# Attention to experts on eight cores: two banks for the gated products of the first step, table loads ahead of waits, one attention slot per expert unit

## The chip, the cores and the metric

The kernel runs on the 8 cores of one Trainium2 chip. Each core works on its own 16 of the 128 images with its own copy of the weights, and no core talks to another. A core has the engines TensorE (PE in the profile), VectorE (DVE), ScalarE (ACT), GpSimd (POOL) and SyncE (SP), which here only issues DMAs. Every engine executes its own instructions strictly in the order in which they were written; engines wait for each other through semaphores. The metric is the device time of the slowest core, in microseconds (us).

## The reference, cut to what matters

Three layers follow each other on a [128, 256, 64] token array: a tokenizer that pools 4x4 patches with attention, a linear attention, and a causal attention with a mixture of 8 experts. The change lies where the last attention hands over to the experts:

```python
x = x + y @ wo.T                                   # the end of the causal attention
flat = _rmsnorm(x, ln2_w).reshape(-1, Cx)
probs = jax.nn.softmax(flat @ router_w.T, axis=-1)
tp, ti = jax.lax.top_k(probs, TOPK)                # TOPK = 2 of NE = 8
tp = tp / (jnp.sum(tp, axis=-1, keepdims=True) + 1e-09)
weights = jnp.sum(tp[..., None] * jax.nn.one_hot(ti, NE, dtype=flat.dtype), axis=1)
out = jnp.zeros_like(flat)
for e in range(NE):                                # w1, w3: 170 x 64, w2: 64 x 170
    hh = jax.nn.silu(flat @ w1[e].T) * (flat @ w3[e].T)
    out = out + weights[:, e:e + 1] * (hh @ w2[e].T)
return x + out.reshape(Bx, Tx, Cx)
```

The kernel computes all 8 experts for all tokens and multiplies by the gate, zero for the 6 that were not chosen.

## The kernel before

**Stages.** A core's 16 images are 4 groups of 4 images. The stages are a (tokenizer), b (linear attention), c (causal attention and router) and d (experts). Each is written as one generator per engine, which yields at the end of each slot. `first_schedule` interleaves the slots of a and b, `second_schedule` those of b, c and d, and the same list of letters sets the order on every engine. Nothing is reordered later.

**Causal attention.** A step of stage c has 12 slots, one per block of scores of a group (3 parts x 4 heads). Work of the two steps after a group is written into the slots of later steps: the last transposed probabilities and their values, the output projection `use_wo` (L1649 in the profile), the sum `add_attention` (tile c_x1), `x_squares`, `roots`, the transposition of the normalised rows (`use_ft`, L1579) and its copy `copy_ft`, then the router: `use_router` (L1585), `router_logits` (tile c_rl), `router_shift` (c_rmx, c_rls), `router_exp` (c_re), `router_probs`, `router_greater` and `router_equal` (c_gt, c_eq), `router_rank` and so on to the gates (c_gt_rows), which pass through DRAM (`gate_lines`) and come back broadcast into `d_gate_slots`. "Slot 4.3" below is slot 3 of the c step that has number 4. There is no group 4, so the c steps 4 to 6 hold only what is left of groups 2 and 3.

**Experts.** Stage d has 8 steps of 512 tokens (half a group each) and each step has 11 units: 3 with the tails of the experts' 170 hidden rows, and 8 with 128 rows of one expert each. A unit n of step t is this chain:

- PE, `hidden`: one matmul into a bank of pH1 (L2165) and one into a bank for the gated factor (L2166). The trace shows each as two matmuls of 64x512. It signals `hidden_mm`.
- ACT, `silu` (L2122): SiLU of the first bank.
- DVE, `product` (L2223): SiLU times the second bank, into one of 12 tiles (d_hidden, d_more_hidden). It signals `hh_ready`, and with this the bank of the gated factor is free.
- POOL, `gate_tail` (L2091) for the 3 tail units; for the others POOL multiplied the tokens by the gate ahead (`gate_tokens`, L2100).
- PE, `down` (L2184), four units together, behind units 3, 7, 11 and so on of the running count.

`freed_by` says which product the PE has to await before it writes the next unit. `own` chooses among three banks per factor from step 1 on. In step 0 the other stage still holds most banks: the first factor alternates between banks 0 and 1 (`n % 2`), and `third` gives the gated factor bank 5 alone as long as n <= `ALONE` = 4, then banks 5 and 7. From unit 5 on PE therefore waits for attention's `x1_ready` once, because bank 7 held the output projection. Bank 4 is still used by attention for transposed probabilities (pPT, odd blocks), bank 6 for the router's logits; step 1's first unit waits for `rl_ready` of the last group for it.

**The order around the hand-over.** After the c slots up to 4.2, 11 empty d slots come (step -1), then unit 0 of step 0, slots 4.3 and 4.4, unit 1, slots 4.5 and 4.6, unit 2, slot 4.7, unit 3, slot 4.8 and so on, one c slot behind each unit.

Of the kernel before, what the change touches and what calls it, by code (L numbers as in the profile page):

```python
# [820 lines left out]
def linear_attention_phase(nc, functions, sem, banks, tile, weights, tokens, h1, h2):  # L821
# [107 lines left out]
    def scalar(act):  # L929
# [47 lines left out]
        def roots(t, u):  # L977
            if has(t):
                act.wait_ge(S["v1_ready"], t + 1)
                wait(act, "rstd_ready", t)  # L980
                functions.load(Functions.ROOT)
                nc.scalar.activation(SD1[:], V1[:], ACT.Sqrt, bias=eps[:]).then_inc(S["sd1_ready"], 1)
            if has(t - 2):
                act.wait_ge(S["nqm_ready"], t - 1)
                wait(act, "rq_ready", t - 2)
                functions.load(Functions.ROOT)
                nc.scalar.activation(SDQ[:], NQM[u % 2][:], ACT.Sqrt).then_inc(S["sdq_ready"], 1)
                act.wait_ge(S["nkm_ready"], t - 1)
                wait(act, "rk_ready", t - 2)
                functions.load(Functions.ROOT)  # L990
                nc.scalar.activation(SDK[:], NKM[:], ACT.Sqrt).then_inc(S["sdk_ready"], 1)
# [216 lines left out]
def causal_attention_phase(nc, functions, ctx, sem, banks, wpack, cpack, H2, before, flat_loaded):  # L1208
# [179 lines left out]
    def scalar(act):  # L1388
# [22 lines left out]
        def roots(t):  # L1411
            if has(t + 2):
                act.wait_ge(S["rv_ready"], t + 3)
                wait(act, "u_ready", t + 2)
                functions.load(Functions.ROOT)
                nc.scalar.activation(RS[:], RV[:], ACT.Sqrt).then_inc(S["rs_ready"], 1)
                act.wait_ge(S["mu2_ready"], t + 3)
                wait(act, "rr_ready", t + 2)
                functions.load(Functions.ROOT)
                nc.scalar.activation(SDM[:], MU2[:], ACT.Sqrt, bias=eps_rms[:]).then_inc(S["sdm_ready"], 1)  # L1420
            if has(t - 1):
                act.wait_ge(S["s3_ready"], t)
                wait(act, "r2_ready", t - 1)
                functions.load(Functions.ROOT)
                nc.scalar.activation(SDX[:], S3[:], ACT.Sqrt, bias=eps_rms[:], scale=1.0 / 64).then_inc(S["sdx_ready"], 1)
# [44 lines left out]
        def router_exp(t):  # L1470
            act.wait_ge(S["rls_ready"], t + 1)
            wait(act, "rp_ready", t)
            functions.load(Functions.LOGARITHM_EXPONENTIAL)
# [500 lines left out]
def experts_phase(nc, functions, sem, banks, tiles, hidden, h1, wpack, gate_lines, mixed, attention, f_loaded, out_stored, out):  # L1974
# [10 lines left out]
    pH1, pH3 = [banks[0], banks[1], banks[3]], [banks[5], banks[7], banks[6]]  # L1985
    pY = [banks[2], banks[4]]
# [9 lines left out]
    ALONE = 4  # L1996
# [14 lines left out]
    def third(t, n):  # L2011

        return 0 if t == 0 and n <= ALONE else own(t, n)

    def freed_by(t, n):

        g = UNITS * t + n
        return g if t == 0 and n <= ALONE else g - 1 if t == 0 or g == UNITS + 1 else g - 2

# [95 lines left out]
    def scalar(act):  # L2115
        def silu(t, u, n):

            k = (UNITS * u + n) % 2
            act.wait_ge(S["hidden_mm"], UNITS * t + (n + 1))
            wait(act, "hh_ready", UNITS * t + (n - 1))  # L2120
            functions.load(Functions.SILU)
# [20 lines left out]
    def tensor(pe):  # L2142
        def hidden(t, u, n):
# [7 lines left out]
            if t == 0 and n == ALONE + 1:  # L2151
# [14 lines left out]
            last = nc.tensor.matmul(pH3[third(t, n)][:], wsb[up_rows, cols], gated[up_rows, :], start=True, stop=True)  # L2166
            last.then_inc(S["hidden_mm"], 1)

        def down(t, n):
# [4 lines left out]
            if t == 1 and n == 0:  # L2174
                pe.wait_ge(attention.signals["pts_odd_ready"], 6 * GROUPS)
# [36 lines left out]
    def vector(dve):  # L2212
# [5 lines left out]
        def product(t, u, n):  # L2218
# [4 lines left out]
            nc.vector.tensor_tensor(HG[(UNITS * t + n) % RING][:], SG[g % 2][:], pH3[third(t, n)][:], ALU.mult).then_inc(S["hh_ready"], 1)  # L2223
# [155 lines left out]
def second_schedule():  # L2379
# [4 lines left out]
    parts += ["c"] * 2 + ["b"] + ["c"] * (c_slots - 2) + ["d"] + ["c"] * (3 * c_slots - 6 + 9) + ["d"] * d_units  # L2384
    rest = ["c"] * (3 * c_slots - 3)
    for n in range(6 * d_units):
        take = 2 if n < 2 else 1
# [127 lines left out]
```

## Time and profile before

| | us |
|---|---|
| median of 3 runs | 559.57 (558.80 to 560.59) |
| the profiled execution | 560.53 |
| span of its slowest core (core 3), from first to last instruction | 558.7 |
| spans of the other cores | 553.4 to 558.3 |
| PE busy in that span | 475.4 (85%) |
| DVE, ACT, POOL busy | 384.3, 294.2, 275.6 |

The span is 1.8 us shorter than the execution's own time. The rows further down are of core 3. In a row of the timeline stand the start, the duration, the engine, the line and what is written from what, then the number of merged instructions, and in brackets how long the engine had been idle and who released it. PEclk is the granted clock of TensorE, where 1.00 is 2.4 GHz and 0.50 is 1.2 GHz.

### The profile page before, as it was taken

To read this page: it belongs to the slowest core of one execution; us is meant where nothing else is said; L and a number is where in the kernel's file an instruction comes from. 1 tells how busy PE (TensorE), PEld (TensorE's weight loads), DVE (VectorE), ACT (ScalarE), POOL (GpSimd) and SP (SyncE) were. 2 spreads that over 40 slices of the span, in tenths; PEclk is the share of its full clock that TensorE was granted. 3 is DMA by queue.
4 is the path that set the end of the run, shared out by engine and by line. 5 is a ranking of instruction groups with operands and counts; after the bars stand their busy time and mean duration, and the time that the engine had idled before them with its cause. 6 is when DMAs were issued, how large, how long until landed. Compare 5 with 4: busy or idle time off the path is not lost. (4 is left out here: it accounts for less than half of the span.)

```text
span 558.7 us, 11269 instructions; the slowest of 8 cores (553.4 to 558.7 us)
## 1 busy us (share of the span) xinstructions
PE 475.4 (85%) x4076; PEld 283.9 (51%) x4076; DVE 384.3 (69%) x728; ACT 294.2 (53%) x692; POOL 275.6 (49%) x255
## 2 busy tenths in 40 slices
PE   1789999999989677865997999998758889999997
PEld 1344555555444335643866778776423334444443
DVE  2555899999999695887487595976455575545453
ACT  3366666756643434742467576586634434444342
POOL 0047677568221223783345364656454464666551
PEclk9999999999999795857699999999876999999999
DMA  8980042140000002001201011039200627767600
GB/s 226 337 279 2 2 152 80 74 152 1 3 1 2 1 2 82 11 0 39 77 19 22 2 39 39 23 69 202 42 0 0 126 44 134 145 152 144 125 19 21
DMA packets 17943, 40.39 MB, mean 72 GB/s; under 512 B 6880, under 2 KB 7136, under 8 KB 16864
## 3 DMA queue, kind: packets, MB, share of 16 engines
q1 hardware_dynamic: 17888, 39.67, 28.1%
q8 instruction: 33, 0.54, 0.4%
q14 instruction: 22, 0.18, 0.1%
HBM read 34.29 MB, written 1.18 MB: 63 GB/s over the span
## 5 line engine op out<-in xcount | busy, mean ns | idle before, releaser
L2165 PE MATMUL bank<-h,d_wsb 64*128 64x512 f32 x176 | 91.6, 646 | 14.5 <-DVE d_hidden L2223 10.7
L2122 ACT ACTIVATE d_silu<-bank 128x512 f32<-128x512 f32 x88 | 52.3, 597 | 79.5 <-PE bank L2166 70.8
L1323 POOL TENSOR_TENSOR c_pr<-c_pr,c_rsum 128x512 f32<-128x512 f32 x48 | 50.3, 1049 | 61.3 <-DVE c_rsum L1764 61.0
L1436 ACT ACTIVATE c_pr<-bank,c_mx 128x128 f32<-128x128 f32 (+1 forms) x128 | 52.5, 428 | 44.5 <-DVE c_mx L1757 44.4
L2166 PE MATMUL bank<-d_gate_slots,d_wsb 64*128 64x512 f32 x128 | 67.4, 647 | 0.0
L2223 DVE TENSOR_TENSOR d_more_hidden<-d_silu,bank 128x512 f32<-128x512 f32 x56 | 38.2, 685 | 35.7 <-ACT d_silu L2122 35.3
L407 ACT ACTIVATE a_wbc<-bank 128x512 f32<-128x512 f32 x64 | 34.7, 594 | 40.6 <-PE bank L576 40.6
L2165 PEld LDWEIGHTS bank<-h,d_wsb 64*128 64x128 f32 x176 | 30.5, 195 | 49.2 <-DVE d_hidden L2223 20.6
L650 DVE TENSOR_TENSOR a_prod<-bank,a_q 128x512 f32<-128x512 f32 x64 | 43.8, 685 | 13.9 <-PE bank L554 13.3
L1757 DVE TENSOR_REDUCE c_mx<-bank 128x2 f32<-128x512 f32 (+1 forms) x48 | 32.5, 681 | 22.7 <-PE bank L1537 14.2
L2100 POOL TENSOR_TENSOR d_gate_slots<-h,d_gate_slots 128x512 f32<-128x512 f32 x32 | 40.9, 1290 | 10.9 <-DMA d_gate_slots<-gate_lines 10.9
L658 DVE TENSOR_TENSOR a_vw<-bank,a_wbc 128x512 f32<-128x512 f32 x64 | 43.3, 676 | 3.4 <-PE bank L558 2.5
L2223 DVE TENSOR_TENSOR d_hidden<-d_silu,bank 128x512 f32<-128x512 f32 x32 | 21.9, 686 | 31.7 <-ACT d_silu L2122 31.7
L666 DVE TENSOR_REDUCE a_ag<-a_vw 128x32 f32<-128x512 f32 x64 | 43.2, 676 | 0.0
L2091 POOL TENSOR_TENSOR d_more_hidden<-d_more_hidden,d_gate_slots 128x512 f32<-128x512 f32 x18 | 22.7, 1275 | 41.0 <-DVE d_more_hidden L2223 40.9
L576 PE MATMUL bank<-a_wt,a_csb 64*64 64x512 f32 x256 | 42.4, 600 | 0.0
L1551 PE MATMUL bank<-c_csb,c_pr 128*128 128x128 f32 x192 | 30.2, 281 | 9.8 <-ACT c_pts L1444 4.6
L558 PE MATMUL bank<-a_x,a_w_value 64*64 64x256 f32 x256 | 33.6, 390 | 1.4 <-DVE a_vw L658 1.4
L554 PE MATMUL bank<-a_x,a_w_key 64*64 64x256 f32 x256 | 32.1, 379 | 2.7 <-DVE a_vw L658 2.7
L1537 PE MATMUL bank<-c_kr,c_qh 128*128 128x256 f32 x128 | 32.8, 379 | 0.0
L558 PE MATMUL bank<-a_early,a_w_value 64*64 64x256 f32 x256 | 32.6, 382 | 0.0
L273 POOL TENSOR_TENSOR a_ls<-a_lg,a_mx 128x512 f32<-128x512 f32 x8 | 8.5, 1058 | 48.8 <-DVE a_mx L682 48.8
(240 smaller groups left out, 1175.8 us busy)
## 6 DMA issues: line engine op xcount, KB each, us to landing
a_x<-in_x SPq DMA_DIRECT2D x4, 2048.0 KB, 13.2
d_gate_slots<-gate_lines SPq DMA_DIRECT2D x16, 512.0 KB, 8.9
a_early<-in_x SPq DMA_DIRECT2D x3, 2048.0 KB, 27.7
d_gate_slots<-gate_lines SPq DMA_DIRECT2D x16, 252.0 KB
a_early<-in_x SPq DMA_DIRECT2D x4, 512.0 KB, 10.4
c_qh<-c_qc SPq DMA_DIRECT2D x16, 128.0 KB, 2.3
h<-c_ft SPq DMA_DIRECT2D x16, 128.0 KB, 2.7
d_gate_slots<-gate_lines SPq DMA_DIRECT2D x8, 168.0 KB
```

Source lines behind the costliest of these rows:

```text
L558: last_v = nc.tensor.matmul(pV[j % 2][out_rows, o], w_value[rows, out_rows], patch_row(X[tv % BUFFERS][rows], 2 * g + r), start=True, stop ...
L576: last = nc.tensor.matmul(dst[out_rows, :], csb[rows, a:a + 64], WT[t % 2][rows, :], start=True, stop=True)
L650: nc.vector.tensor_tensor(by_patch(products_of(CHUNKS * t + p)), by_patch(pK[p % 2][:]), over_pixels(Q[t % 2][:, 32 * p:32 * p + 32]), ALU ...
L658: nc.vector.tensor_tensor(VW[j % 2][:], pV[j % 2][:], WBC[j % 4][:], ALU.mult).then_inc(S["vw_ready"], 1)
L666: nc.vector.tensor_reduce(AG[t % 2][:, 32 * g:32 * g + 32], by_patch(VW[j % 2][:]), AX.X, ALU.add).then_inc(S["ag_ready"], 1)
L1323: nc.gpsimd.tensor_tensor(p, p, each(RSUM[n % 4][:, 0:segments], 512 // segments), ALU.mult).then_inc(S["probs_ready"], 1)
L1436: last = nc.scalar.activation(PR[n % 4][:, o], pS[n % 3][:, o], ACT.Exp, bias=MX[n % 3][:, b:b + 1], accum_out=SUM[n % 4][:, b:b + 1])
L2100: nc.gpsimd.tensor_tensor(gates, F2[u][:], gates, ALU.mult).then_inc(S["xg_ready"], 1)
L2122: nc.scalar.activation(SG[k][:], pH1[own(t, n)][:], ACT.Silu).then_inc(S["silu_ready"], 1)
L2165: nc.tensor.matmul(pH1[own(t, n)][:], wsb[gate_rows, cols], F2[u][gate_rows, :], start=True, stop=True)
L2166: last = nc.tensor.matmul(pH3[third(t, n)][:], wsb[up_rows, cols], gated[up_rows, :], start=True, stop=True)
L2223: nc.vector.tensor_tensor(HG[(UNITS * t + n) % RING][:], SG[g % 2][:], pH3[third(t, n)][:], ALU.mult).then_inc(S["hh_ready"], 1)
```

## The change

It has three parts.

1. **Two banks in step 0.** `third` now gives banks 5 and 4 in turn for the whole of step 0 (`first_pH3`), `ALONE` is gone, and `freed_by` makes unit n of step 0 wait for the product of unit n - 2 instead of n - 1. Since bank 4 was attention's, unit 1 waits for all copies of odd blocks (`pts_odd_ready`). Bank 7 is now first used by unit 2 of step 1, which waits for `x1_ready`. Bank 4 is also the output bank of step 1, so the first `down` of step 1 waits for `hh_ready` of all 11 units of step 0.
2. **Table loads ahead of waits.** In `roots` of stages b and c, in `router_exp` and in `silu` the load is written ahead of the waits of its activation.
3. **One attention slot per unit.** Slots 4.3 and 4.4 now stand ahead of unit 0; units 0 and 1 follow each other without a slot between them; from unit 1 on one c slot follows each unit. Unit 2 and all later ones have one c slot fewer ahead of them than before, unit 0 has two more. The last c slot stands behind unit 9 of step 2 instead of unit 8. No computation is added or removed except table loads: there were 18, there are 16.

```diff
         def roots(t, u):
+            if has(t) or has(t - 2):
+                functions.load(Functions.ROOT)
             if has(t):
                 act.wait_ge(S["v1_ready"], t + 1)
                 wait(act, "rstd_ready", t)
-                functions.load(Functions.ROOT)
                 nc.scalar.activation(SD1[:], V1[:], ACT.Sqrt, bias=eps[:]).then_inc(S["sd1_ready"], 1)
...
         def router_exp(t):
+            functions.load(Functions.LOGARITHM_EXPONENTIAL)
             act.wait_ge(S["rls_ready"], t + 1)
             wait(act, "rp_ready", t)
-            functions.load(Functions.LOGARITHM_EXPONENTIAL)
...
+    first_pH3 = [banks[5], banks[4]]
...
-    ALONE = 4
...
     def third(t, n):
-        return 0 if t == 0 and n <= ALONE else own(t, n)
+        return first_pH3[n % 2] if t == 0 else pH3[own(t, n)]
     def freed_by(t, n):
         g = UNITS * t + n
-        return g if t == 0 and n <= ALONE else g - 1 if t == 0 or g == UNITS + 1 else g - 2
+        return g - 1 if t == 0 or g == UNITS + 1 else g - 2
...
+            functions.load(Functions.SILU)
             act.wait_ge(S["hidden_mm"], UNITS * t + (n + 1))
             wait(act, "hh_ready", UNITS * t + (n - 1))
-            functions.load(Functions.SILU)
...
-            if t == 0 and n == ALONE + 1:
+            if t == 0 and n == 1:
+                pe.wait_ge(attention.signals["pts_odd_ready"], 6 * GROUPS)
+            if t == 1 and n == 2:
                 pe.wait_ge(attention.signals["x1_ready"], GROUPS)
...
             if t == 1 and n == 0:
-                pe.wait_ge(attention.signals["pts_odd_ready"], 6 * GROUPS)
+                pe.wait_ge(S["hh_ready"], UNITS)
...
-    parts += ["c"] * 2 + ["b"] + ["c"] * (c_slots - 2) + ["d"] + ["c"] * (3 * c_slots - 6 + 9) + ["d"] * d_units
-    rest = ["c"] * (3 * c_slots - 3)
+    parts += ["c"] * 2 + ["b"] + ["c"] * (c_slots - 2) + ["d"] + ["c"] * (3 * c_slots + 5) + ["d"] * d_units
+    rest = ["c"] * (3 * c_slots - 5)
     for n in range(6 * d_units):
-        take = 2 if n < 2 else 1
+        take = 1 if n > 0 else 0
```

The diff shifts the line numbers of the kernel by 1 or 2 up to line 2162; from the product on they agree.

How the order moves on ScalarE at the hand-over: from the last copy of probabilities (c_pts7) to the sum's squares. Before:

```order
L1444 ACTIVATE c_pts7<-bank4 128x512
L75 ACT_TABLE_LOAD
L2122 ACTIVATE d_silu0<-bank0 128x512
L1449 ACTIVATE c_yt1<-bank3 128x512
L75 ACT_TABLE_LOAD
L1474 ACTIVATE c_re<-c_rls 128x64
L75 ACT_TABLE_LOAD
L2122 ACTIVATE d_silu1<-bank1 128x512
L2122 ACTIVATE d_silu0<-bank0 128x512
L1460 ACTIVATE c_xsq<-c_x1 128x512
```

And after:

```order
L1442 ACTIVATE c_pts7<-bank4 128x512
L1447 ACTIVATE c_yt1<-bank3 128x512
L1472 ACTIVATE c_re<-c_rls 128x64
L75 ACT_TABLE_LOAD
L2120 ACTIVATE d_silu0<-bank0 128x512
L2120 ACTIVATE d_silu1<-bank1 128x512
L2120 ACTIVATE d_silu0<-bank0 128x512
L2120 ACTIVATE d_silu1<-bank1 128x512
L1458 ACTIVATE c_xsq<-c_x1 128x512
```

The copy of the attention's values and the router's Exp now stand ahead of the first SiLU, and one table load is left of three.

On TensorE at the same place, where L1573 is the last block of attention's values, L1649 (after: L1647) the output projection and L2165/L2166 one expert unit. Before:

```order
L1551 MATMUL bank<-c_csb,c_pr 128x128 x4
L2165 MATMUL bank<-h,d_wsb 128x512
L2166 MATMUL bank<-h,d_wsb 128x512
L1573 MATMUL bank<-c_pts,c_vt 32x128 x16
L2165 MATMUL bank<-h,d_wsb 128x512
L2166 MATMUL bank<-h,d_wsb 128x512
L1649 MATMUL bank<-c_wsb,c_yt 128x64 x8
```

And after:

```order
L1571 MATMUL bank<-c_pts,c_vt 32x128 x16
L2165 MATMUL bank<-h,d_wsb 128x512
L2166 MATMUL bank<-h,d_wsb 128x512
L2165 MATMUL bank<-h,d_wsb 128x512
L2166 MATMUL bank<-h,d_wsb 128x512
L1647 MATMUL bank<-c_wsb,c_yt 128x64 x8
```

The values' matmuls move ahead of unit 0, and units 0 and 1 stand side by side.

On VectorE from the router's logits on (L2223 is an expert unit's product). Before:

```order
L1825 COPY c_rl<-bank6 128x64
L2223 TENSOR_TENSOR d_hidden0<-d_silu0,bank5 128x512
L1829 TENSOR_REDUCE c_rmx<-c_rl 128x8
L1832 TENSOR_TENSOR c_rls<-c_rl,c_rmx 128x64
L2223 TENSOR_TENSOR d_hidden1<-d_silu1,bank5 128x512
L1836 TENSOR_REDUCE c_rz<-c_re 128x8
L1839 RECIPROCAL c_rrz<-c_rz 128x8
L1842 TENSOR_TENSOR c_rp<-c_re,c_rrz 128x64
L1777 TENSOR_TENSOR c_x1<-c_u_3,bank7 128x512
L1856 TENSOR_TENSOR c_gt<-c_rp 128x512
L1860 TENSOR_TENSOR c_eq<-c_rp 128x512
L2223 TENSOR_TENSOR d_hidden2<-d_silu0,bank5 128x512
```

And after:

```order
L1827 TENSOR_REDUCE c_rmx<-c_rl 128x8
L1830 TENSOR_TENSOR c_rls<-c_rl,c_rmx 128x64
L2223 TENSOR_TENSOR d_hidden0<-d_silu0,bank5 128x512
L2223 TENSOR_TENSOR d_hidden1<-d_silu1,bank4 128x512
L1834 TENSOR_REDUCE c_rz<-c_re 128x8
L1837 RECIPROCAL c_rrz<-c_rz 128x8
L1840 TENSOR_TENSOR c_rp<-c_re,c_rrz 128x64
L2223 TENSOR_TENSOR d_hidden2<-d_silu0,bank5 128x512
L1775 TENSOR_TENSOR c_x1<-c_u_3,bank7 128x512
L1854 TENSOR_TENSOR c_gt<-c_rp 128x512
L1858 TENSOR_TENSOR c_eq<-c_rp 128x512
L2223 TENSOR_TENSOR d_hidden3<-d_silu1,bank4 128x512
```

The router's shift moves ahead of the first product, the product of unit 2 ahead of attention's sum and the two comparisons, and the products alternate between banks 5 and 4.

## Rows read from the trace of the kernel before

**Rows 1.** Windows: stretch, length, each engine's busy us (x instructions), PEclk, DMA share, GB/s.

```profile
411.00:424.00 13.00, 7.94 (x16) 2.20 (x16) 6.62 (x10) 5.28 (x8) 9.13 (x7) 0.50 0.00 0
...
424.00:435.00 11.00, 10.08 (x48) 4.59 (x48) 7.71 (x15) 3.55 (x7) 3.48 (x3) 0.82 0.00 0
...
460.00:475.00 15.00, 15.00 (x83) 6.46 (x82) 7.37 (x12) 6.83 (x12) 7.62 (x7) 1.00 0.72 135
```

**Rows 2.** Timeline of the hand-over: start, duration, engine, line, tiles, [idle before <-releaser].

```profile
400.71 0.60 ACT L1444 ACTIVATE c_pts<-bank 128x512 f32<-128x512 f32 x1 [1.15 <-PE bank L1551]
...
402.61 1.72 PE L1573 MATMUL bank<-c_pts,c_vt 128*32 128x128 f32 x32
...
402.72 1.28 ACT L75 ACT_TABLE_LOAD   x1 [1.41 <-PE bank L2166]
...
404.01 0.60 ACT L2122 ACTIVATE d_silu<-bank 128x512 f32<-128x512 f32 x1
...
404.64 0.69 DVE L2223 TENSOR_TENSOR d_hidden<-d_silu,bank 128x512 f32<-128x512 f32 x1 [4.19 <-ACT d_silu L2122]
...
405.38 0.69 PE L2165 MATMUL bank<-h,d_wsb 64*128 64x512 f32 x1 [1.05 <-DVE d_hidden L2223]
...
406.78 1.28 ACT L75 ACT_TABLE_LOAD   x1 [1.68 <-DVE c_rls L1832]
...
408.35 1.28 ACT L75 ACT_TABLE_LOAD   x1
```

**Rows 3.** Timeline, units 1 to 3 of step 0.

```profile
411.01 1.22 PE L2165 MATMUL bank<-h,d_wsb 64*128 64x512 f32 x1 [2.58 <-DVE d_hidden L2223]
...
412.31 0.68 DVE L1777 TENSOR_TENSOR c_x<-c_u,bank 128x512 f32<-128x512 f32 x1
...
413.14 0.60 ACT L2122 ACTIVATE d_silu<-bank 128x512 f32<-128x512 f32 x1 [2.90 <-PE bank L2166]
...
414.00 1.75 DVE L1860 TENSOR_TENSOR c_eq<-c_rp 128x512 f32<-128x512 f32 x1
...
415.67 0.67 DVE L2223 TENSOR_TENSOR d_hidden<-d_silu,bank 128x512 f32<-128x512 f32 x1
...
416.26 0.67 DVE L1782 TENSOR_REDUCE c_s<-c_xsq 128x8 f32<-128x512 f32 x1
```

**Rows 4.** Windows of one microsecond around the clock's return.

```profile
403.00:404.00 1.00, 1.00 (x28) 0.92 (x23) 0.00 (x0) 1.00 (x1) 0.00 (x0) 0.51 0.00 0
...
404.00:405.00 1.00, 0.33 (x12) 0.06 (x4) 0.36 (x1) 0.99 (x2) 0.00 (x0) 1.00 0.00 0
```

**Rows 5.** Lines on PE in step 0: busy us, mean ns, idle before.

```profile
L1649 PE MATMUL bank<-c_wsb,c_yt 128*128 128x64 f32 x16 | 2.0, 278 | 0.0
```

**Rows 6.** Timeline, end of step 0 and start of step 1.

```profile
422.01 1.28 ACT L75 ACT_TABLE_LOAD   x1 [1.28 <-PE bank L2166]
...
428.84 1.95 PE L2184 MATMUL bank<-d_hidden,d_wsb 128*64 128x256 f32 x16
...
429.45 0.68 ACT L1468 ACTIVATE c_ft<-bank,c_wsb 128x512 f32<-128x512 f32 x1
...
430.72 0.69 PE L2165 MATMUL bank<-h,d_wsb 64*128 64x512 f32 x1
...
431.77 1.07 PE L1585 MATMUL bank<-c_wsb,c_ft 128*128 128x16 f32 x8
...
431.89 0.60 ACT L2122 ACTIVATE d_silu<-bank 128x512 f32<-128x512 f32 x1 [1.76 <-PE bank L2166]
...
435.18 0.22 DVE L1825 COPY c_rl<-bank 128x64 f32<-128x64 f32 x1
...
435.55 0.66 PE L2165 MATMUL bank<-h,d_wsb 64*128 64x512 f32 x1 [0.79 <-DVE c_rl L1825]
```

**Rows 7.** Timeline, unit 0 of step 2.

```profile
456.24 0.59 PE L2165 MATMUL bank<-h,d_wsb 64*128 64x512 f32 x1
```

**Rows 8.** Timeline, first Sqrt of stage b: table load, activation, reciprocal.

```profile
184.89 1.28 ACT L75 ACT_TABLE_LOAD   x1 [1.22 <-DVE b_v L1118]
...
186.51 0.20 DVE L1148 RECIPROCAL b_rstd<-b_sd 128x8 f32<-128x8 f32 x1 [0.43 <-ACT b_sd L982]
```

More of the change, by code:

```diff
@@ L985, in roots @@
                 wait(act, "rq_ready", t - 2)
-                functions.load(Functions.ROOT)
                 nc.scalar.activation(SDQ[:], NQM[u % 2][:], ACT.Sqrt).then_inc(S["sdq_ready"], 1)
@@ L989, in roots @@
                 wait(act, "rk_ready", t - 2)
-                functions.load(Functions.ROOT)
                 nc.scalar.activation(SDK[:], NKM[:], ACT.Sqrt).then_inc(S["sdk_ready"], 1)
@@ L1411, in roots @@
         def roots(t):
+            if has(t + 2) or has(t - 1):
+                functions.load(Functions.ROOT)
             if has(t + 2):
@@ L1414, in roots @@
                 wait(act, "u_ready", t + 2)
-                functions.load(Functions.ROOT)
                 nc.scalar.activation(RS[:], RV[:], ACT.Sqrt).then_inc(S["rs_ready"], 1)
@@ L1418, in roots @@
                 wait(act, "rr_ready", t + 2)
-                functions.load(Functions.ROOT)
                 nc.scalar.activation(SDM[:], MU2[:], ACT.Sqrt, bias=eps_rms[:]).then_inc(S["sdm_ready"], 1)
@@ L1423, in roots @@
                 wait(act, "r2_ready", t - 1)
-                functions.load(Functions.ROOT)
                 nc.scalar.activation(SDX[:], S3[:], ACT.Sqrt, bias=eps_rms[:], scale=1.0 / 64).then_inc(S["sdx_ready"], 1)
@@ L2165, in hidden @@
             nc.tensor.matmul(pH1[own(t, n)][:], wsb[gate_rows, cols], F2[u][gate_rows, :], start=True, stop=True)
-            last = nc.tensor.matmul(pH3[third(t, n)][:], wsb[up_rows, cols], gated[up_rows, :], start=True, stop=True)
+            last = nc.tensor.matmul(third(t, n)[:], wsb[up_rows, cols], gated[up_rows, :], start=True, stop=True)
             last.then_inc(S["hidden_mm"], 1)
@@ L2222, in product @@
             wait(dve, "w2_mm", UNITS * t + n - RING + 1)
-            nc.vector.tensor_tensor(HG[(UNITS * t + n) % RING][:], SG[g % 2][:], pH3[third(t, n)][:], ALU.mult).then_inc(S["hh_ready"], 1)
+            nc.vector.tensor_tensor(HG[(UNITS * t + n) % RING][:], SG[g % 2][:], third(t, n)[:], ALU.mult).then_inc(S["hh_ready"], 1)
         def output(t):
```

## Prediction

> **What bounds the kernel now.** I read the table of windows first, then the timeline at the hand-over. From 460 us on TensorE is busy all the time at the full clock: 15.00 of 15 us [rows 1]. Nothing but less TensorE work would help there, and the change leaves that work alone. From 411 to 424 us it is busy 7.94 of 13 us at a granted clock of 0.50, which is 1.2 GHz, and from 424 to 435 at 0.82 [rows 1]. So 9 busy us at half speed or thereabouts and some 5 us of idling lie in step 0 of the experts. What is saved there moves everything behind it, since the experts' later steps are one chain: their gate loads on SP are issued on `hidden_mm` of earlier steps, thus on TensorE's own progress.
>
> In step 0 one bank for the gated factor makes each unit a closed ring: TensorE, SiLU, product, TensorE. From the row of a product to TensorE's next start it takes 0.74 us (404.64 to 405.38) [rows 2]; TensorE needs 2.13 us at the low clock (411.01 to 413.14) [rows 3] or 1.17 at the full one (430.72 to 431.89) [rows 6] until SiLU starts; from SiLU to product 0.63 [rows 2]. A ring is thus 3.5 or 2.5 us. On top of that, four things are caught in it: three table loads of 1.28 us around units 0 and 1 [rows 2], one of which waited 1.68 us for the router's c_rls, which itself stood behind product 0; the product of unit 2, which was ready at 413.8 (413.14 + 0.63) and came at 415.67 because attention's sum and the comparisons stood ahead of it [rows 3]; a SiLU load that was issued only when unit 4 had ended, after 1.28 us of idling [rows 6]; and at the end a wait of 0.79 us for c_rl [rows 6]. Unit 0 of step 1 starts at 435.55 [rows 6].
>
> **The change, part by part, as one walk through step 0.** Everything up to the last copied probabilities stays: they end at 401.3 (400.71 + 0.60) [rows 2]. I give each step the time it would have on the clock of this trace.
>
> *Values, router's Exp, first SiLU.* The values move ahead of unit 0, start at 401.4 and take 1.72 us at the low clock [rows 2], to 403.1. ScalarE copies them (0.2 + 0.60, to 403.9), computes the router's Exp (0.29, from the end of one load at 408.06 to the next at 408.35 [rows 2]; its input, c_rls, no longer stands behind a product and is ready by 401.5), and loads SiLU's table (1.28) to 405.5. Product 0 comes at 406.1, where it came at 404.64 [rows 2]: this part alone loses 1.5 us. That the load is written ahead of the wait is worth nothing at this place, as unit 0 (403.1 + 2.13 = 405.2) is done about when the load is.
>
> *Units 1 and 2.* Unit 1 needs no product now. At the low clock it starts 1.7 behind unit 0, at 404.8, signals at 406.9, and product 1 is at 407.6, where it was near 410.3: two table loads and the wait for c_rls are gone. The output projection follows, 2.0 us [rows 5] when fast. The question is the clock. In the trace it came back within 403 to 404 [rows 4], after TensorE had worked without a gap from 400.60. Now there is a hole of 0.7 us ahead of the values, so I take the return as late, in the middle of the projection: it ends at 408.9. Unit 2 signals at 410.1, product 2 is at 410.8.
>
> *Sum, comparisons, unit 3.* Product 2 now stands ahead of the sum. The sum starts 0.6 later, at 411.4, and the next product comes 3.36 us after it, as before (412.31 to 415.67) [rows 3]: product 3 at 414.7. These comparisons still sit in the ring, one unit further on. Two banks help here: TensorE and SiLU have done units 3 and 4 by then, so c_s3 (0.59 behind, 0.67 long [rows 3]) and product 4 follow at once.
>
> *Root and SiLU loads.* The root's load is over by then. Its activation waits for c_s3 (to 416.0) and takes 0.3, the SiLU load runs at once, 416.35 to 417.65, where it was issued at 422.01 [rows 6]. Product 5 is at 418.3.
>
> *To step 1.* Unit 7 starts 0.74 later, 419.05. TensorE had idled around 412 to 415, so I take it and units 5 and 6 at the low clock: 1.7 to 420.75. Four `down` units 1.95 [rows 6], the transposition 0.65 (an estimate from the router's 1.07 [rows 6], which has twice as many matmuls), unit 8 1.17 to SiLU at 424.55, the copy c_ft 0.5 later and 0.68 long [rows 6], the router 1.07 [rows 6] to 426.9, unit 10 1.17, SiLU and product 0.63 + 0.6, c_rl, and 0.37 from c_rl's start to TensorE (435.18 to 435.55) [rows 6]. Unit 0 of step 1 starts at 429.6 instead of 435.55: **5.9 us earlier**. The wait for c_rl gets longer, about 1.7 us of idling against 0.79, as it now stands behind product 10; this is in the sum. GpSimd's chain (tails, residual, c_before) ends by 420 in this walk and is needed only from 420.6 on, so it takes no part.
>
> *Step 1.* From 435.55 to unit 0 of step 2 at 456.24 [rows 7] it was 20.7 us. The last router's Exp and its two loads move behind SiLU 1, which delays SiLU 2 by about 1.6 us against its unit, but the product after it comes ahead of the comparisons instead of behind them. Walking it the same way I find 20.2 to 21.2. I take 0, with 0.5 to either side.
>
> *Loads ahead of waits elsewhere.* In stage b the first root load had ScalarE idle for 1.22 us before it [rows 8], so it can be hidden whole. But VectorE, which takes the root next, was idle only 0.43 us [rows 8]: other work stands ahead there. So the gain is **0.4 us**. The root loads of stage c start straight behind other work, none had an idle gap before it: 0.
>
> *Sum.* 5.9 + 0.4 + 0 = 6.3 us. On the profiled execution 560.5 - 6.3 = 554.2; on the median, which is 1.0 below it, 559.6 - 6.3 = **553.3**.
>
> Two places of the Trainium skill bear on this. The rows show a table load of 1.28 us and an activation that starts 0.01 us behind it (402.72 + 1.28, then 404.01) [rows 2]. "ScalarE: Activation LUTs", section "What ACT_TABLE_LOAD costs", adds about 1.38 us of drain to each switch; by that page the two loads that go would be worth 2.8 us more than by the rows. The rows show no drain, and the trace decides. And on the clock: rows 1 and 4 show it low after gaps and full after work without gaps; "TensorE: Matmul & The Clock Gate", section "HAM oscillation", says the same of loops that idle between bursts, and by it two units side by side are the way to get the clock back, which is the first rival below.
>
> **The rivals.** *A, the clock is back at once.* If TensorE is at the full clock from 404 on and stays there, the projection ends 1.8 us earlier and units 5 to 7 save 0.9. Then step 1 starts at 427 and the gain is 8.6 + 0.4: 550.6. For it: four matmul groups now stand in a row. Against it: the clock fell in the trace after gaps such as this step still has (413 to 416 us). *B, the clock stays low as long as before.* It was low from 411 to past 424 [rows 1]. If it now never comes back before 424, projection and unit 2 cost 2.5 us more, and the `down` group about 0.9: a gain of 2.5 + 0.4, 556.7. *C, the gain doesn't reach the end.* Some transfer or the last group's router would have to be the true limit of step 1 or 2. Against it: VectorE and GpSimd are at 7.4 and 7.6 of 15 us while TensorE is at 15 [rows 1]. Only stage b's 0.4 would be left: 559.2. *D, slower.* One mechanism: the low clock outlasts step 0. Were all of the walk at the low clock, projection, `down`, router and units 8 and 10 would cost 6.8 us more and step 1 would start at 436.4, later than before. That is the point from which it decides; step 1 packs TensorE more tightly, and about 6 us of its work doubled, half of it hidden by waits, gives another 3: 563. Against it: between 424 and 435, with units as sparse as in the new order, the clock did come back [rows 1].
>
> **How the numbers follow.** Forecast 48 in 100, A 25, B 16, C 6, D 5. The likeliest is the forecast: 553.3. The range from 549.8 to 557.3 takes in A with the 0.5 of step 1 and B with the same, and leaves out C and D, and a little of each end. About 0.3% (1.7 us) is what a measurement of this kernel can tell from no change. The forecast, A and B lie beyond it, less a small part of B: 0.88 faster, 0.07 within, 0.05 slower.
>
> **What would show it right or wrong.** In the profile of the changed kernel the first SiLU of the experts should come about 1.5 us later, behind one load instead of three; product 3 where product 2 was, or earlier; the SiLU load behind the root at once; unit 0 of step 1 about 6 us earlier relative to the last copied probabilities, with some 1.7 us of idling for c_rl ahead of it; and the same distance as before from there to step 2 and to the end. PEclk between 404 and 424 tells the forecast from A and B. I would be wrong if that distance grew by what step 0 gained, or if stage b's first block ended more than 0.4 us earlier.

## The result and the profile after

The changed kernel takes 553.24 us in the median of 4 runs (552.23 to 554.62), the kernel before 560.08 in the median of its 4 runs beside it. The ratio is 0.9878 with a 95% interval of 0.9857 to 0.9900: 6.8 us faster. Forecast were 553.3 us and a range of 549.8 to 557.3. So the time is that of the forecast, but the parts of which it is made are not, and that is what the rest is about.

Two distances carry the comparison, taken on each of the eight cores as differences of starts: **step 0**, from ScalarE's last copy of the probabilities (c_pts) to the last copy c_rl, behind which TensorE may begin step 1; and **the rest**, from there to the last output. Before, step 0 took 34.2 us in the mean over the cores (33.1 to 34.5) and the rest 120.3 (all cores within 0.03). After, step 0 takes 27.4 (27.2 to 28.6) and the rest 122.8 (121.8 to 123.5). So step 0 gains 6.8, the rest loses 2.5. The last copy itself comes 2.9 us earlier in the mean (398.4 to 395.5).

The windows of the changed kernel on core 1, its slowest; they answer to [rows 1]. Columns as there.

```profile
411.00:424.00 13.00, 10.86 (x52) 4.29 (x48) 7.70 (x18) 5.75 (x9) 5.88 (x5) 0.89 0.00 0
424.00:435.00 11.00, 10.49 (x54) 4.62 (x56) 3.79 (x7) 5.40 (x8) 4.08 (x4) 0.84 0.74 159
435.00:450.00 15.00, 11.86 (x54) 4.29 (x52) 11.84 (x21) 4.94 (x10) 7.62 (x6) 0.89 0.05 10
464.00:479.00 15.00, 15.00 (x86) 6.52 (x84) 7.90 (x12) 7.36 (x13) 8.70 (x7) 1.00 0.66 135
```

From 411 to 424 TensorE is now busy 10.86 us at a granted clock of 0.89, where it was 7.94 at 0.50. From 464 it is full again. New is the third row: in step 1, the clock is at 0.89 although nothing there was meant to change. In the kernel before (core 3), whose step 1 starts at 435.55 [rows 6], the first 15 us of it read:

```profile
435.00:450.00 15.00, 12.13 (x68) 5.22 (x68) 9.91 (x17) 7.54 (x12) 8.79 (x7) 1.00 0.57 117
```

The timeline of step 0 on the same core; it answers to [rows 2, 3].

```profile
396.46 0.60 ACT L1442 ACTIVATE c_pts<-bank 128x512 f32<-128x512 f32 x1 [1.15 <-PE bank L1549]
...
397.20 1.94 PE L1571 MATMUL bank<-c_pts,c_vt 128*32 128x128 f32 x32 [0.78 <-ACT c_pts L1442]
...
399.95 1.28 ACT L75 ACT_TABLE_LOAD   x1
...
401.25 1.08 ACT L2120 ACTIVATE d_silu<-bank 128x512 f32<-128x512 f32 x2
...
401.88 1.28 DVE L2223 TENSOR_TENSOR d_hidden<-d_silu,bank 128x512 f32<-128x512 f32 x2 [5.01 <-ACT d_silu L2120]
...
408.07 1.74 DVE L1858 TENSOR_TENSOR c_eq<-c_rp 128x512 f32<-128x512 f32 x1
...
409.73 0.68 DVE L2223 TENSOR_TENSOR d_hidden<-d_silu,bank 128x512 f32<-128x512 f32 x1
...
410.46 1.17 PE L2165 MATMUL bank<-h,d_wsb 64*128 64x512 f32 x1 [3.28 <-DVE d_hidden L2223]
...
411.36 1.28 ACT L75 ACT_TABLE_LOAD   x1
```

The first SiLU comes 4.79 us behind the last copy (401.25 - 396.46), before 3.30 (in the mean over the cores 4.8 and 3.0). SiLU and products now stand in pairs (x2): the ring is open. The SiLU load at 411.36 has no idle time ahead of it; in [rows 6] it had 1.28.

The end of step 0 and the first 20 us of step 1; the first three rows answer to [rows 6].

```profile
423.70 0.22 DVE L1823 COPY c_rl<-bank 128x64 f32<-128x64 f32 x1
424.06 1.06 PE L2165 MATMUL bank<-h,d_wsb 64*128 64x512 f32 x1 [1.65 <-DVE c_rl L1823]
...
425.98 2.31 PE L2184 MATMUL bank<-d_more_hidden,d_wsb 128*64 128x256 f32 x12
...
437.66 1.75 DVE L1858 TENSOR_TENSOR c_eq<-c_rp 128x512 f32<-128x512 f32 x1
...
440.06 0.69 PE L2165 MATMUL bank<-h,d_wsb 64*128 64x512 f32 x1 [2.24 <-DVE d_hidden L2223]
...
441.64 1.05 PE L2165 MATMUL bank<-h,d_wsb 64*128 64x512 f32 x1
...
442.62 2.94 PE L2184 MATMUL bank<-d_hidden,d_wsb 128*64 128x256 f32 x16
```

Two waits of TensorE, 1.65 us for c_rl and 2.24 us for a product behind the comparisons, are each followed by work at the low clock: 1.06 us a matmul instead of 0.69 or 0.59, and 2.94 instead of 1.95 for the `down` group.

In the kernel before (core 3) the comparisons ran beside a `down` group, and the wait behind them was shorter:

```profile
443.37 1.95 PE L2184 MATMUL bank<-d_more_hidden,d_wsb 128*64 128x256 f32 x16
...
444.21 1.18 DVE L1856 TENSOR_TENSOR c_gt<-c_rp 128x512 f32<-128x512 f32 x1
...
447.72 0.69 PE L2165 MATMUL bank<-h,d_wsb 64*128 64x512 f32 x1 [1.34 <-DVE d_hidden L2223]
```

Stage b's first root answers to [rows 8]; the 1.22 us of idling ahead of the load are gone.

```profile
183.56 1.28 ACT L75 ACT_TABLE_LOAD   x1
...
185.88 0.19 DVE L1147 RECIPROCAL b_rstd<-b_sd 128x8 f32<-128x8 f32 x1
```

From the start of ScalarE's last two copies a_wbc ahead of it to this reciprocal it takes 3.42 us (core 1) instead of 3.93 (core 3).

### The profile page after: what moved, and what is told of

It is laid out like the page before. It is cut to its first block and busy times, and to the rows that moved or that the text cites. A ratio compares the mean times of both kernels' runs of the same rounds, so it can differ in the third digit from the quotient of the medians.

```text
span 550.4 us, 11268 instructions; the slowest of 8 cores (547.8 to 550.4 us)
## 1 busy us (share of the span) xinstructions
PE 469.1 (85%) x4076; PEld 278.6 (51%) x4076; DVE 381.7 (69%) x728; ACT 291.7 (53%) x690; POOL 275.6 (50%) x255
## 3 DMA queue, kind: packets, MB, share of 16 engines
q1 hardware_dynamic: 17888, 39.67, 27.8%
## 5 line engine op out<-in xcount | busy, mean ns | idle before, releaser
L2165 PE MATMUL bank<-h,d_wsb 64*128 64x512 f32 x176 | 89.3, 635 | 10.3 <-DVE d_hidden L2223 7.4
L2166 PE MATMUL bank<-d_gate_slots,d_wsb 64*128 64x512 f32 x128 | 66.0, 636 | 0.0
L2223 DVE TENSOR_TENSOR d_more_hidden<-d_silu,bank 128x512 f32<-128x512 f32 x56 | 38.4, 686 | 37.4 <-ACT d_silu L2120 37.3
L2165 PEld LDWEIGHTS bank<-h,d_wsb 64*128 64x128 f32 x176 | 30.0, 191 | 45.0 <-issue 17.8
L1755 DVE TENSOR_REDUCE c_mx<-bank 128x2 f32<-128x512 f32 (+1 forms) x48 | 32.5, 681 | 20.2 <-PE bank L1535 14.2
L2223 DVE TENSOR_TENSOR d_hidden<-d_silu,bank 128x512 f32<-128x512 f32 x32 | 21.9, 686 | 29.0 <-ACT d_silu L2120 29.0
L1549 PE MATMUL bank<-c_csb,c_pr 128*128 128x128 f32 x192 | 29.9, 278 | 9.8 <-ACT c_pts L1442 4.6
```

Source lines behind the costliest of these rows:

```text
L2165: nc.tensor.matmul(pH1[own(t, n)][:], wsb[gate_rows, cols], F2[u][gate_rows, :], start=True, stop=True)
L2166: last = nc.tensor.matmul(third(t, n)[:], wsb[up_rows, cols], gated[up_rows, :], start=True, stop=True)
```

## The experiments

**The three parts, alone and in pairs.** The change has three parts that can be built one by one. *Bank*: two banks for the gated products of step 0. *Loads*: table loads ahead of the waits. *Order*: one attention slot per unit. In the table, "step 0" and "rest" are the two distances from above, as means over eight cores; the extremes of the rest stand beside it where the cores differ by more than half a microsecond.

| parts | ratio to before (95%) | step 0 | rest |
|---|---|---|---|
| none | 1 | 34.2 | 120.3 |
| bank | 0.9943 (0.9922 to 0.9963) | 30.8 | 120.3 |
| loads | 0.9893 (0.9874 to 0.9913) | 30.6 | 119.5 |
| order | 1.0147 (1.0126 to 1.0169) | 38.9 | 124.1 (121.8 to 126.0) |
| bank, loads | 0.9840 (0.9814 to 0.9866) | 28.2 | 119.6 |
| bank, order | 1.0037 (1.0020 to 1.0055) | 29.5 | 125.8 |
| loads, order | 1.0103 (1.0074 to 1.0132) | 36.4 | 124.8 (121.8 to 126.1) |
| all (first) | 0.9878 (0.9857 to 0.9900) | 27.4 | 122.8 (121.8 to 123.5) |
| all (again) | 0.9901 (0.9878 to 0.9923) | 27.8 | 122.2 (121.7 to 123.4) |

The bank alone, in its core:

```diff
+    first_pH3 = [banks[5], banks[4]]
-        return 0 if t == 0 and n <= ALONE else own(t, n)
+        return first_pH3[n % 2] if t == 0 else pH3[own(t, n)]
```

> The kernel before with the second bank alone: in step 0 of the experts product n writes bank 5 or 4 in turn instead of bank 5 only, and the waits move with it; the order of the slots and the places of the table loads are those of before. My theory (the gain of step 0 is shared by the parts): the bank takes away the wait of unit n for product n-1 in units 1 to 4, the last c_pts copy to the last c_rl copy falls from 34.5 to 31 to 32.5 us, the kernel by 2 to 3.5 us (ratio 0.994 to 0.996). Rival one (the bank is the whole gain): 27 to 28 us from copy to c_rl, ratio about 0.988. Rival two (SiLU and its table loads pace step 0 whatever the bank): 34 to 34.5 us, ratio 0.999 to 1.001.

Measured: 0.9943, within my theory's range, and 30.8 us, just below its 31 to 32.5; neither rival holds.

The loads alone (stages b and c are changed in the same way as this line of the experts):

```diff
+            functions.load(Functions.SILU)
             act.wait_ge(S["hidden_mm"], UNITS * t + (n + 1))
             wait(act, "hh_ready", UNITS * t + (n - 1))
-            functions.load(Functions.SILU)
```

> The kernel before with the table loads alone issued ahead of the waits, slots and banks untouched. My theory: stage b 0.4 us earlier from the c_gate weights' copy to the first root, and in step 0 of the experts three loads of 1.28 us that the trace of before shows behind their releasers; together 2.5 to 3.5 us (ratio 0.994 to 0.9955). Rival one (they are the whole gain): ratio 0.988. Rival two (a load that is issued earlier is only waited on earlier, since ScalarE is not the last to arrive): 0.4 us at most, ratio 0.999.

Measured: 0.9893, 5.9 us, about twice what I had expected, and close to the whole gain of the change (rival one's 0.988 lies within the interval). Of the means over the cores, step 0 gains 3.6 us, the rest 0.8, and the last copy of the probabilities comes 1.2 us earlier. The timeline of this kernel (core 0) shows where in step 0:

```profile
399.18 1.28 ACT L75 ACT_TABLE_LOAD   x1
400.58 0.60 ACT L2120 ACTIVATE d_silu<-bank 128x512 f32<-128x512 f32 x1
...
402.06 1.26 DVE L1830 TENSOR_TENSOR c_rls<-c_rl,c_rmx 128x64 f32<-128x64 f32 x1
402.74 1.28 ACT L75 ACT_TABLE_LOAD   x1
404.31 1.28 ACT L75 ACT_TABLE_LOAD   x1
```

No load has idle time ahead of it, where [rows 2] show 1.41 and 1.68 us. SiLU 0 is 2.0 us behind the last copy (1.9 to 2.0 on all cores), where it was 2.3 to 3.3, and the load for the router's Exp runs beside c_rls (402.06 to 403.32) instead of starting behind it. Step 0's 3.6 us are nearly the 3.8 us of the three loads that the trace of before shows behind a wait (402.72 and 406.78 [rows 2], 422.01 [rows 6]): in this closed ring such a load was paid about in full.

The order alone:

```diff
-    parts += ["c"] * 2 + ["b"] + ["c"] * (c_slots - 2) + ["d"] + ["c"] * (3 * c_slots - 6 + 9) + ["d"] * d_units
-    rest = ["c"] * (3 * c_slots - 3)
+    parts += ["c"] * 2 + ["b"] + ["c"] * (c_slots - 2) + ["d"] + ["c"] * (3 * c_slots + 5) + ["d"] * d_units
+    rest = ["c"] * (3 * c_slots - 5)
-        take = 2 if n < 2 else 1
+        take = 1 if n > 0 else 0
```

> The kernel before with the new order of slots alone: one attention slot per unit from unit 1 on instead of two for the first two units and one for each after. My theory: the hand-over loses one or two table loads between the first exponentials and the first SiLU, and the comparisons fall behind other units; 1.5 to 3 us gained in step 0, and step 1 loses 1.5 to 3 us already here if the order is what costs step 1, so ratio 0.997 to 1.001 (rival one). If step 1's loss is the low clock that follows a long wait of TensorE for c_rl, this kernel shows it only when that wait is as long (1.5 us or more) as in the changed kernel: with a wait of under 1 us, step 1 stays at 36.3 us and the ratio is 0.994 to 0.997. Rival two (the order is the whole gain): ratio 0.988.

Measured: 1.0147, 8.2 us slower: step 0 takes 4.7 us more and the rest 3.8. No theory had this. Core 3 of this kernel, timeline and then a window:

```profile
403.47 1.28 ACT L75 ACT_TABLE_LOAD   x1 [1.25 <-PE bank L2166]
...
405.39 0.69 DVE L2223 TENSOR_TENSOR d_hidden<-d_silu,bank 128x512 f32<-128x512 f32 x1 [6.34 <-ACT d_silu L2122]
...
406.14 1.22 PE L2165 MATMUL bank<-h,d_wsb 64*128 64x512 f32 x1 [2.70 <-DVE d_hidden L2223]
...
408.14 3.67 PE L1649 MATMUL bank<-c_wsb,c_yt 128*128 128x64 f32 x16
```

```profile
402.00:422.00 20.00, 13.79 (x38) 6.19 (x36) 8.18 (x11) 4.88 (x9) 10.35 (x8) 0.50 0.00 0
```

With one bank, unit 1 must wait for product 0. The kernel before has the values' matmuls to do in that time; the new order has put them ahead of unit 0, so nothing is left for the gap. On this core the clock then stays at 0.50 for 20 us on end, where it was back at 404 before [rows 4], and the projection takes 3.67 us instead of 2.00 [rows 5]. That the order loses in step 0 only beside the single bank is borne out below: with two banks and the new order step 0 comes to 29.5 us, against 30.8 with the old order.

> The changed kernel once more, on the same chip as its three parts, as the measure for them. Expected 0.9878 of the time before, within its interval of 0.9857 to 0.9900; last c_pts copy to last c_rl 27.2 us and from there to the second output 37.8 or 39.4 us, by core. If the length of step 1 hangs on the clock, the cores should share between these two values in another way than in the first profile; if it is the order alone, every core should show the same as before.

Measured: 0.9901, just outside the interval of the first measurement. The cores do share out anew: in the first profile five cores had 123.4 in the rest, now two; in step 0 one core had more than 28 us, now three have (28.9). No core has a value between. So step 1's length isn't set by the order of the instructions alone.

> The changed kernel without its new order of slots: second bank and early table loads, with the two attention slots per unit of before for the first two units. The runs of the parts alone gave -3.2 us for the bank (0.9943), -5.9 us for the loads (0.9893) and +8.2 us for the order of slots (1.0147). Theory one, now mine (bank and loads add up, and the order of slots costs something even beside them): 0.984 of before, 550.3 us, last c_pts copy to last c_rl 26 to 28 us and step 1 at its 36.3 us. Theory two (bank and loads take away the same waits, and the order is what makes room for both): 0.989 to 0.990, 29 to 30 us from copy to c_rl.

> The changed kernel without the second bank: early table loads and the new order of slots. If the loss of the order alone (+8.2 us) lies in units that wait for the product before them while the clock is low, it stays here, and loads and order add up: 0.9893 + 0.0147 = 1.004, 561.6 us. If it lies in late table loads, the early loads take it away: about 0.990, 554 us. In step 0 the first would show as matmuls of units 1 to 6 at 1.2 us each up to 20 us behind the first, the second as their clock back within 8 us.

> The changed kernel with its table loads back behind their waits: second bank and the new order of slots. If the second bank is what removes the loss of the order: the low clock of step 0 ends within 8 us behind unit 0, as in the changed kernel, and the loads' part (5.9 us alone) or less is missing: 0.995 to 0.999, 556 to 559 us. If parts only add up: 0.9943 + 0.0147 = 1.009, 564 us.

Measured: 0.9840, 1.0103 and 1.0037. Bank and loads add up (0.9943 + 0.9893 - 1 = 0.9836): theory one of the first. Without the bank the loss of the order stays, 36.4 us in step 0, and the ratio is above either figure that I had given. Without the loads it lies between the two that I had given: step 0 comes to 29.5, but the rest pays 5.5 us, with the granted clock at 0.78 in the 30 us behind c_rl on every core. Read down the table, the order costs 8.2 us alone, 11.8 beside the loads, 5.3 beside the bank, and beside both still 2.1 to 3.4 (0.9878 and 0.9901 against 0.9840; the first pair's intervals overlap, the second's don't). There it saves 0.3 to 0.8 us in step 0 and loses 2.6 to 3.3 behind it. It is a part of the change that takes back, not one that makes room.

**What costs step 1.** First the wait for c_rl:

```diff
-                if n == 2 and has(t - 2):
+                if n == (1 if t - 2 == GROUPS - 1 else 2) and has(t - 2):
                     router_logits(t - 2)
```

> The changed kernel with the router logits of the last group issued one unit earlier, so that the copy c_rl stands ahead of product 10 on VectorE and TensorE finds it done before unit 0 of step 1. Theory one (step 1's loss of 1.5 to 3.1 us comes of the 1.65 us wait for c_rl and the low clock behind it): the wait falls to under 0.5 us, unit 0 of step 1 starts at full clock, and from the last c_pts copy to the last output it takes 1.5 to 4 us less: 0.982 to 0.987 of before. Theory two (step 1 loses by the order of its slots, the comparisons one unit later): c_rl comes earlier but step 1 takes as much longer, ratio as the changed kernel's, 0.988 to 0.990.

Measured: 0.9874, between the ranges of the two theories, with step 0 in 25.9 us. The wait for c_rl is gone on all cores; the rest is still 122.3 in the mean, against theory one. But the cores tell more: two have 120.3, two 121.9, four 123.45. Here is the timeline of core 3 (120.29) and, below, of core 0 (123.45) of this one kernel, in the same place:

```profile
436.53 1.75 DVE L1858 TENSOR_TENSOR c_eq<-c_rp 128x512 f32<-128x512 f32 x1
...
438.93 0.69 PE L2165 MATMUL bank<-h,d_wsb 64*128 64x512 f32 x1 [2.23 <-DVE d_hidden L2223]
...
439.90 0.59 PE L2165 MATMUL bank<-h,d_wsb 64*128 64x512 f32 x1
```

```profile
437.54 1.75 DVE L1858 TENSOR_TENSOR c_eq<-c_rp 128x512 f32<-128x512 f32 x1
...
439.94 1.22 PE L2165 MATMUL bank<-h,d_wsb 64*128 64x512 f32 x1 [2.23 <-DVE d_hidden L2223]
440.95 1.06 PE L2165 MATMUL bank<-h,d_wsb 64*128 64x512 f32 x1
```

And the windows of ten microseconds around c_eq, core 3 and then core 0:

```profile
436.00:446.00 10.00, 7.77 (x44) 3.15 (x42) 8.69 (x18) 3.46 (x7) 5.51 (x5) 1.00 0.00 0
```

```profile
437.00:447.00 10.00, 7.76 (x30) 3.08 (x28) 7.56 (x15) 2.27 (x5) 5.49 (x5) 0.66 0.00 0
```

The same program, the same wait of 2.23 us, 1.01 us apart. On one core the clock stays at 1.00, on the other it is 0.66 in the window, and the rest is 3.16 us longer. That difference is the clock's alone. The whole table goes by it: on every core of the changed kernel's two profiles, 0.94 in the 30 us behind c_rl goes with 121.8 us, and 0.89 with 123.4. The nine cores at 121.8 have one stretch at 0.50 in step 1, seven of them behind the wait for the comparisons and two behind the wait for c_rl; the seven at 123.4 have one behind each. Core 1 of the second profile (121.8 us) is one of the two:

```profile
424.00:434.00 10.00, 9.56 (x50) 4.21 (x51) 3.06 (x6) 4.35 (x6) 3.68 (x3) 0.83 0.80 173
438.00:448.00 10.00, 7.77 (x44) 3.32 (x42) 8.67 (x18) 3.57 (x7) 5.00 (x4) 1.00 0.00 0
```

Then the place of the comparisons:

```diff
-        take = 1 if n > 0 else 0
+        take = (2 if n == 9 else 1) if n > 0 else 0
```

> The changed kernel with one attention slot more at unit 9 of step 0, so that from there the slots of attention stand beside the same units as in the kernel before. In the changed kernel the two comparisons c_gt and c_eq of step 1 stand between products 15 and 16 instead of 14 and 15, behind the down projections and not beside them; TensorE idles 2.2 us in front of unit 18 and the granted clock is low behind that. Theory one (that shift is step 1's loss): last c_rl copy to last output back from 121.8 or 123.4 to 119.5 to 120.3 us on every core, step 0 as in the changed kernel (27.2 or 28.9 us), ratio 0.983 to 0.987. Theory two (the longer wait for c_rl is the cause): step 1 stays at 121.8 to 123.4 us, ratio 0.988 to 0.990.

Measured: 0.9799 (0.9776 to 0.9821), 549.6 us; the rest 119.7 us on seven cores and 119.9 on the eighth, all at a clock of 1.00. That is theory one for the rest; the ratio is below its 0.983 because of step 0. (My text counted the products one too high: they are 14 and 15, before 13 and 14.) The timeline of its core 0:

```profile
420.52 0.22 DVE L1823 COPY c_rl<-bank 128x64 f32<-128x64 f32 x1
...
421.12 0.59 PE L2165 MATMUL bank<-h,d_wsb 64*128 64x512 f32 x1
...
428.11 1.95 PE L2184 MATMUL bank<-d_more_hidden,d_wsb 128*64 128x256 f32 x16
...
428.95 1.19 DVE L1854 TENSOR_TENSOR c_gt<-c_rp 128x512 f32<-128x512 f32 x1
...
432.45 0.69 PE L2165 MATMUL bank<-h,d_wsb 64*128 64x512 f32 x1 [1.34 <-DVE d_hidden L2223]
```

c_gt now runs beside the `down` group, so TensorE has work, and its wait shrinks from 2.24 to 1.34 us; the clock holds. The one slot at unit 9 also brings c_rl ahead of the last product, so step 0 is 25.3 us and unit 0 of step 1 follows without a wait. Step 0 gave 2 us more than I had expected, step 1 what I had expected. So the edit takes away both waits at once, and what the comparisons' place alone would give, with the wait for c_rl left in, wasn't tried; removing the wait for c_rl alone left the rest at 122.3. Of the 2.5 to 3.1 us by which the changed kernel's rest is longer than this one's, only 0.6 is the order as such (120.3 against 119.7 at full clock); the rest is the clock, 1.5 or 3.2 us, by core.

**Filling the waits.** If the clock falls because TensorE waits, work put into the wait should hold it.

```diff
+            if t == 1 and n == 7:
+                pe.wait_ge(S["silu_ready"], UNITS * t + n - 2)
+                for _ in range(5):
+                    nc.tensor.matmul(pH1[own(t, n)][:], wsb[64:128, 0:128], F2[u][64:128, :], start=True, stop=True)
```

> The changed kernel with five more matmuls of 64x512 (their result is overwritten by the next unit) in the 2.2 us in which TensorE waits for product 15 in step 1; 5 x 0.43 us. Nothing else moves, so the wait itself stays. Theory one (most of step 1's loss is the low clock behind the wait, 1.6 or 3.1 us): with TensorE busy the clock stays at 1.00 from 438 to 445 and last c_rl to last output is 120.3 us on every core, ratio 0.985 to 0.987. Theory two (the wait itself is the loss): 121.8 to 123.4 us as in the changed kernel, or more by the matmuls added, ratio 0.988 to 0.992.

Of this kernel's core 0, first the view of the added line (instructions, count, shortest, median and longest duration in ns, first and last start), then a window.

```profile
L2148 PE MATMUL bank<-h,d_wsb x10: 589/589/589, 437.0 to 440.8; 64*128 64x512 f32 x10
```

```profile
435.00:450.00 15.00, 14.10 (x66) 6.50 (x66) 11.48 (x22) 5.02 (x9) 7.13 (x7) 1.00 0.08 17
```

The first row shows that five calls are ten matmuls, so 4.4 us of filling instead of the 2.15 that I had meant; the second shows the clock at 1.00, where the changed kernel has 0.89 in the same stretch. Behind the filled wait the clock now falls on none of the eight cores, where it fell on 14 of the changed kernel's 16: the cause is confirmed. Behind the wait for c_rl, which was left as it is, it still falls on four cores (rest 123.6 us; 121.9 on the other four). The time isn't better, 0.9913, and the 120.3 us of theory one are missed: the fill runs 2.0 us past product 15 and eats what the clock gives back.

The same in step 0, on the kernel without the new order:

```diff
+            if t == 0 and n == 4:
+                pe.wait_ge(attention.signals["x1_ready"], GROUPS)
+                for _ in range(7):
+                    nc.tensor.matmul(banks[7][:], wsb[64:128, 0:128], F2[0][64:128, :], start=True, stop=True)
```

> The changed kernel without its new order of slots (the kernel that took 0.984), with seven more matmuls of 64x512 (result never read) ahead of unit 4 of step 0, where TensorE idles 4.25 us for product 2 behind the comparisons. Theory one (the clock of unit 4 to 7 is low because of this wait, as in step 1): the clock stays at 1.00 behind 409, matmuls 0.59 instead of 1.05 us, last c_pts copy to last c_rl falls from 27.6 or 28.5 to 25 to 26 us, ratio 0.979 to 0.981. Theory two (ScalarE and VectorE pace these units, and a faster TensorE only waits longer): 27.6 to 28.5 us as before, ratio 0.984. A third outcome, if the matmuls added push unit 4 back: 0.985 to 0.988.

Measured: 0.9920, the third outcome, and worse than its 0.988; again twice the filling, 6.0 us for a wait of 4.25. On six cores step 0 takes 28.3 to 29.9 us; on cores 3 and 7 34.2. The windows of core 1 and, below, of core 3, whose fills both begin at 403.9:

```profile
405.00:410.00 5.00, 5.00 (x16) 2.20 (x16) 3.39 (x4) 2.86 (x3) 3.77 (x4) 1.00 0.00 0
```

```profile
405.00:410.00 5.00, 5.00 (x8) 1.88 (x7) 3.43 (x4) 2.88 (x4) 3.78 (x4) 0.50 0.00 0
410.00:415.00 5.00, 5.00 (x9) 2.15 (x8) 0.00 (x0) 0.00 (x0) 2.29 (x2) 0.50 0.00 0
```

On core 3 the clock fell all the same and stayed at 0.50 through 10 us of unbroken work, in which the fill took nearly twice as long. Whether a fill of the right length pays wasn't tried.

**A shorter block on VectorE.** On the kernel without the new order:

```diff
                         router_greater(t - 2)
+                    if n == 7:
                         router_equal(t - 2)
```

> The changed kernel without its new order of slots (0.984), and with the comparison c_eq one slot later than c_gt instead of right behind it, for all groups. Theory one (what stops TensorE is the length of the block on VectorE between two products, 2.9 us): two blocks of 1.2 and 1.7 us, product 2 of step 0 comes 1.7 us earlier, the clock falls later or not at all, copy to c_rl 25.5 to 27 us, ratio 0.980 to 0.983. Theory two (the second block then meets x_sums or falls behind the down projections and stops TensorE just as long, with a low clock in step 1): step 1 at 121 to 123 us, ratio 0.985 to 0.990.

Measured: 0.9799 (0.9780 to 0.9819), 549.04 us, against 0.9840 without it. The ratio is at the edge of theory one's range, but by the places it isn't theory one: step 0 gained only 0.8 us (28.2 to 27.4), the rest nothing; the last copy of the probabilities comes 1.6 us earlier (397.1 to 395.4). The edit moves c_eq for all four groups, and stage c is where most of it tells: between the 13th and the 19th of ScalarE's 24 copies c_pts every core takes 30.2 to 30.3 us, without the edit 31.0 to 31.1. Which wait it takes away there stays open. This kernel and the one with the slot at unit 9 are the fastest of the study, 4 to 5 us below the changed kernel (549.0 and 549.6 against 553.2 and 554.0); the two edits together weren't tried.

## Why the prediction was right, and where it wasn't

*Step 0.* Forecast 5.9 us, measured 6.8 in the mean and 7.2 between the two slowest cores. The walk holds in its places on those two: SiLU 0 1.5 us later (4.79 against 3.30); the SiLU load behind the root at once; 1.65 us of idling for c_rl where I had 1.7. What was mis-sized is the clock's return. I had it in the middle of the projection; in the trace it is back within unit 0, and the projection takes 2.00 us; counted from the last copy, product 5 comes 0.8 us ahead of the forecast. And I had units 5 to 7 at the low clock to their end, but the clock is back at 1.00 from 414 on, and the `down` group starts at 415.08, which is 1.4 us ahead. That is some way towards rival A, whose 8.6 us it did not reach since the clock did fall once more, behind the wait that ends at 410.46.

*Step 1.* This is the term that failed: 0, with 0.5 to either side. It lost 1.5 or 3.1 us by core, 2.5 in the mean. The walk had priced its products and table loads and named no fall of the clock, and had of the wait for c_rl that it "is in the sum"; what follows such a wait wasn't. Steps 2 and later take what they took before, so all of the loss lies in step 1, and the distance to the end, which was to stay the same, is longer by it. Rival D had the right mechanism, a low clock that outlasts step 0, in the wrong size and with the wrong trigger: not step 0's packing carried over, but two waits in step 1 itself, of which I had seen one. The other, comparisons that no longer run beside the `down` group, follows from a slot that the order leaves out as early as unit 1 of step 0.

*Ahead of step 0.* Forecast 0.4, measured 0.5 at stage b's first root; I had named more than 0.4 a sign of being wrong, and VectorE's idle time of 0.43 us [rows 8] was not the bound that I took it for. But the last copy comes 2.9 us earlier in the mean (2.3 in the second profile), and on the slowest cores 4.25. Of the 2.9, 1.4 lie ahead of that first root's reciprocal (186.5 to 185.0 us in the mean), and beyond the load's 0.5 the change touches nothing there: these 0.9 us are luck, and another kernel with early loads has that reciprocal at 186.7 in the mean. The other 1.4 lie between it and the last copy (211.9 to 210.5). In the means over the cores, the profiles with late loads have 210.9 to 211.9 there, those with early loads 210.4 to 211.2, and 209.6 where c_eq was moved too. So the early root loads of stage c seem to be worth something, where I had 0, but how much, and by which wait, stays open. With step 0's 6.8, step 1's -2.5 and this 2.9 the mean core has 7.2; the forecast had 5.9, 0 and 0.4. That the sum came out is thus luck in part: a loss of 2.5 us that I had put at nothing met 3.4 us of gains beyond the forecast.

*Who earned it.* I had credited step 0's gain to the order as much as to bank and loads: "two table loads and the wait for c_rls are gone". True of the trace, but not of the cause. With bank and loads and the old order all three loads are still there (399.57, 401.97 and 403.92 on core 1 of that kernel), none has idle time ahead of it, the wait for c_rls has shrunk to 0.39 us, and the kernel is faster.

*Load and clock.* The rows after the change again have an activation 0.02 us behind a load of 1.28 us (399.95, then 401.25). They show no drain such as the Trainium skill adds to a switch in "ScalarE: Activation LUTs", section "What ACT_TABLE_LOAD costs"; the trace decides as before. On the clock, the Trainium skill, "TensorE: Matmul & The Clock Gate", section "HAM oscillation", has gaps between bursts bring it down. The trace agrees for both waits of step 1, and shows more than I had taken from it: a single wait of 1.65 or 2.23 us is enough on some cores, and on others of the same kernel it isn't.

## What to carry to other kernels

Issue a table load ahead of the wait of its activation wherever an engine stands in a ring: here it cost nothing and was the largest of the three parts. When the order of two interleaved streams is shifted, look beyond the place at which it is shifted: check what stands beside each long block of the engine that is waited for, all the way down, since one slot decides whether the others have work meanwhile. Price a wait of TensorE not by its length but with what the clock takes behind it, and build the parts of a change singly before believing the sum.

## What the runs showed that I had not expected

A wait of 2.23 us costs 0, 1.6 or 3.16 us more behind it, by core, in the same execution of the same program (granted clock 1.00 or 0.66 over 10 us for the first and the last); so the rest of that one kernel comes in three sharp values, 120.3, 121.9 and 123.45 us, and nothing between. And once low, the clock can stay at 0.50 through 10 us of unbroken matmuls (core 3 with the fill), while it holds at 1.00 on a core whose fill began at the same time.
